# A vision tower's weight preparation and class row spread over its token, attention and last stages, with VectorE scaling the quantised weights' tiles

## What was changed

`weight_phase` and `split_phase` are gone. The projections' weights and the class token's layer norm are loaded and turned in `token_phase`, behind its last products. The class token's query, key, value and the scales are computed in the first steps of the attention pipeline. In that pipeline w1 and w3 are quantised in 16 turns of 64 rows of each, one turn every two steps: VectorE finds the maximum in the even step and scales and rounds (by an added constant) in the odd one, with the clipping left out; ScalarE subtracts the constant to bf16, and the result goes to DRAM. W_org, down and up are loaded in the pipeline's first eight steps, and ScalarE finds their maxima in its last eight. The class rows' block turns W_org on TensorE, splits all three weights into f16 pairs as it goes, loads the quantised weights back through transposing transfers, and uses the f16 pairs for the class rows' base product. The class rows' expert product moves to the last stage's first steps, and the last stage's rows are loaded after its first items. Buffers are shared accordingly.

```diff
+PAIR_SLOTS = (0, 1, 10, 11, 12, 13, 14, 15)
 # token_phase, SyncE behind store 1; TensorE, ScalarE and VectorE behind the last products
+                        for n, (rows_in, flat, _) in enumerate(tiles):
+                            sp.dma_start(flat..., rows_in).then_inc(s["flat"], 16)
+                pe.wait_ge(s["flat"], 16 * 5)
+                pe.wait_ge(s["staged"], groups)
+                for n, (_, flat, _) in enumerate(tiles):
...
+                    transpose_tile(pe, turned[n].rearrange("p (t k) -> p t k", t=KT), flat, ident).then_inc(s["flat_t"], 1)
+                for n in range(3):
+                    act.wait_ge(s["flat_t"], n + 1)
+                    act.activation(tiles[n][2], turned[n]..., ACT.Copy).then_inc(s["flat_out"], 1)
-def weight_phase(nc, w, ident, dram):
...
 # attend_phase, the pipeline over the items
+                    def quant_in(b, turn, k):
+                        if k == 0:
+                            after(sp, s["qw"], turn)
+                            for n, m in enumerate(("w1", "w3")):
+                                sp.dma_start(raw[64 * n:64 * n + 64, :], dram[m][bass.ds(turn * 64, 64), :]).then_inc(s["raw"], 16)
+                    def quant_out(b, turn, k):
+                        if k == 1:
+                            sp.wait_ge(s["qw"], turn + 1)
+                            for n, m in enumerate(("q1", "q3")):
+                                sp.dma_start(dram[m][bass.ds(turn * 64, 64), :], q16[64 * n:64 * n + 64, :]).then_inc(s["qstored"], 16)
-                    pipeline(sp, [(store_pair, -5), (load, 3), (turn_h, 1), (turn_l, 1), (store, -3), (reload, 0)], 8, 28)
+                    pipeline(sp, [(store_pair, -5), (load, 3), (turn_h, 1), (turn_l, 1), (store, -3), (reload, 0),
+                                  (ffn_in, 0), (bias_rows, 0), (quant_out, -1), (quant_in, 1)], 8, 28)
+                    def integers(b, turn, k):
+                        if k == 1:
+                            act.wait_ge(s["qbig"], turn + 1)
+                            after(act, s["qstored"], 32 * turn)
+                            act.activation(q16, raw, ACT.Copy, bias=-MAGIC).then_inc(s["qw"], 1)
+                    def sizes(b, turn, k):
+                        if isinstance(b, int) and b >= B - KT:
...
+                                act.activation(junk, w["ffn"][:, 2 + t, :], ACT.Abs, accum_out=topcol[:, t:t + 1]).then_inc(s["size"], 1)
-                                   (high, 2)], 8, 28)
+                                   (high, 2), (integers, 0), (sizes, -5)], 8, 28)
+                    def prepare(b, turn, k):
+                        if not isinstance(b, int) or b > 2:
+                            return
+                        if b == 0:
+                            class_row()
+                            low_weights(1)
+                        elif b == 1:
+                            score_weights()
+                        else:
+                            low_weights(2)
+                            bias_pieces()
+                    def quantum(b, turn, k):
+                        if k == 0:
+                            dve.wait_ge(s["raw"], 32 * (turn + 1))
+                            dve.tensor_reduce(wam[:], raw, X, ALU.max, apply_absolute_value=True).then_inc(s["wam"], 1)
...
+                            dve.reciprocal(winv[:], wsc[:]).then_inc(s["winv"], 1)
+                        else:
+                            dve.wait_ge(s["winv"], turn + 1)
+                            ts(raw, raw, winv[:], MAGIC, ALU.mult, ALU.add).then_inc(s["qbig"], 1)
+                    scales()
+                    low_weights(0)
-                    pipeline(dve, [(stats_1, -3), (o_low, -2), (low_1, -4), (keep, 0), (norm_a, 3), (residual, -2), (mean_out, -4),
-                                   (softmax, 0), (norm_o, -1), (x_low, 2)], 8, 28)
+                    pipeline(dve, [(stats_1, -3), (o_low, -2), (low_1, -4), (keep, 0), (norm_a, 3), (prepare, 3), (quantum, 0),
+                                   (residual, -2), (mean_out, -4), (softmax, 0), (norm_o, -1), (x_low, 2)], 8, 28)
 # attend_phase, the class rows
+                    for i in range(KT):
+                        for m, q in (("w1", "q1"), ("w3", "q3")):
+                            sp.dma_start_transpose(w[m][:, :, i * P:(i + 1) * P], dram[q][i * P:(i + 1) * P, :]).then_inc(s["wT"], 16)
+                    def org(kt):                                          # ScalarE
+                        act.wait_ge(s["orgt"], kt + 1)
+                        act.activation(w["org_tile"](kt, 0), turned[kt % 2][:], ACT.Copy, scale=scale[:, 0:1]).then_inc(s["ohigh"], 1)
+                    def org(kt):                                          # VectorE; rest(t) the same for down and up
+                        dve.wait_ge(s["ohigh"], kt + 1)
+                        dve.scalar_tensor_tensor(w["org_tile"](kt, 1), turned[kt % 2][:], scale[:, 0:1], w["org_tile"](kt, 0),
+                                                 ALU.mult, ALU.subtract).then_inc(s["olow"], 1)
-                            pe.matmul(y[:B, cols], xlcT[:, kt, :], w["org"][:, kt, cols], start=(kt == 0), stop=False)
+                            hi, lo = (w["org_pair"](kt, part, half) for part in range(2))
+                            pe.matmul(y[:B, cols], carried["xlcTh"][:, kt, :], hi, start=(kt == 0), stop=False)
...
-def split_phase(nc, w, ident, carried, xc_dram):
...
 # last_phase
                     def load_xt(b, turn, odd):
-                        sp.wait_ge(s["rows"], 80)
+                        sp.wait_ge(s["warm"], 1)
-                    pipeline(pe, [(down, 0), (base(0, 0, 2), 0), (linear1, -2), (base(0, 2, KT), 0), (logits, -1),
+                    pipeline(pe, [(down, 0), (base(0, 0, 2), 0), (linear1, -2), (base(0, 2, KT), 0), (class_turn, -1), (logits, -1),
                                   (base(1, 0, 4), 0), (turn_p, -1), (base(1, 4, KT), 0), (read_x, -1), (up(0), 0),
-                                  (read_c, -1), (up(1), 0), (linear2, -2)], 6, 28)
+                                  (read_c, -1), (up(1), 0), (class_up, 0), (linear2, -2)], 6, 28)
```

More of the change, by code:

```diff
@@ L117, in ps, with grid, product_grid @@
             return ctx.enter_context(nc.psum_tensor(name, shape, F32))
-        W = sb("tok_w", [P, T, B])
+        Q = w["quant"].rearrange("p s d -> p (s d)")
+        K = w["small"].rearrange("p s d -> p (s d)")
+        F = w["ffn"].rearrange("p s d -> p (s d)")
+        R = w["room"].rearrange("p s d -> p (s d)")
+        def grid(flat, start):
+            return flat[:, start:start + GROUP * WIDTH].rearrange("p (j k) -> p j k", j=GROUP)
+        def product_grid(flat, start):
+            return flat[:, start:start + GROUP * CHUNKS * B].rearrange("p (j a b) -> p j a b", j=GROUP, a=CHUNKS)
+        W = K[:, 0:T * B].rearrange("p (h b) -> p h b", h=T)
         Wswap = sb("tok_wswap", [P, T, B])
-        A1 = sb("tok_a1", [P, T, CHUNKS])
-        A2 = sb("tok_a2", [P, T, CHUNKS])
+        A1, A2 = (K[:, T * B + i * T * CHUNKS:T * B + (i + 1) * T * CHUNKS].rearrange("p (h a) -> p h a", h=T) for i in range(2))
         rate = sb("tok_rate", [P, T])
@@ L134, in token_phase @@
-        pw = sb("tok_pow", [P, T, 2], I32)
+        early = [R[:, i * 2 * T:(i + 1) * 2 * T].rearrange("p (h c) -> p h c", c=2) for i in range(7)]
+        ldt = early[0]
+        e = {n: early[1 + i] for i, n in enumerate(("k", "r", "q", "two", "dt"))}
+        pw = early[6].bitcast(I32)
         c = {n: sb("tok_c" + n, [P, 1]) for n in ("p", "half", "fl", "c", "sign", "gt", "sg", "og", "g255", "g768", "m")}
-        c2 = {n: sb("tok_d" + n, [P, 2, T]) for n in
-              ("x", "v", "k", "f", "t", "a", "em", "e1", "s", "s2", "ur", "ui")}
@@ L138, in token_phase @@
[L138 to L141, removed]
+        BLOCK = T * CHUNKS
+        b4 = {n: Q[:, i * BLOCK:(i + 1) * BLOCK].rearrange("p (h a) -> p h a", h=T)
+              for i, n in enumerate(("x", "v", "k", "f", "fc", "e", "s", "c", "er", "ei", "t"))}
+        at2, at1 = 11 * BLOCK, 11 * BLOCK + 12 * 2 * T
@@ L154, in token_phase @@
         full = [P, GROUP, CHUNKS, B]
+        cls, xT = w["quant"][:, 2, :], w["class_xT"]
+        tiles = [(dram["wqk"].rearrange("(h c) d -> h c d", c=2)[:, 0, :], w["flat_q"], w["wq"]),
+                 (dram["wqk"].rearrange("(h c) d -> h c d", c=2)[:, 1, :], w["flat_k"], w["wk"]),
+                 (dram["wv"], w["quant"][:, 4, :], w["wv"]),
+                 (dram["wo"].rearrange("(t p) h -> p t h", p=P), w["quant"][:, 5, :], w["wo"].rearrange("p (t k) -> p t k", t=KT)),
+                 (dram["wrouter"], w["quant"][:, 6, :], w["wrouter"])]
+        rawkeys = sb("tok_keys", [EXPERTS, P])
+        top2w, wm, wvec = sb("tok_top2w", [P, 2]), sb("tok_wm", [1, 1]), sb("tok_wvec", [1, 2])
+        ones_row = sb("tok_ones", [1, P])
+        st, mv, tick = sb("tok_st", [P, 2, 6]), sb("tok_mv", [P, 2]), sb("tok_tick", [P, 1])
```

(148 more changed lines are left out.)

854 lines of the change are left out of this document (381 added, 473 removed).

## The computation

```python
h = tok(log_dt, Lambda, x, 1024)                       # (32, 128, 1024): a sum over 64 states per channel
h = concatenate([cls_tok broadcast, h], axis=1)        # 129 rows for each of the 32 items; row 0 is the class row
h = h + attn(layernorm(h), Wqk, bqk, Wv, bv, Wo, bo)   # 8 heads of 16
h = h + ffn(layernorm(h), W_org, down, up, keys, Wq)   # base product + 8 experts of rank 64, softmax over experts per item
h = h + eta * (softmax(max - m @ m.T) @ m) + m  with m = layernorm(h)
h = h + quant_mlp(layernorm(h), w1, b1, w3, b3)        # both linears on int8-like values:
    # s = max(max|w| of a row / 127, 1e-8);  q = clip(round(w / s), -127, 127) * s   (the same for the activations)
```

## Baseline

| what | value |
|---|---|
| median of 3 runs | 2013.67 us (2008.14 to 2017.37) |
| profiled execution, its own time | 2014.32 us |
| span of its profile | 2012.3 us |
| TensorE busy | 1717.9 us (85% of the span) |
| VectorE busy | 1487.8 us (74%) |
| ScalarE busy | 827.8 us (41%) |
| mean granted TensorE clock | 0.881 of full speed |
| token stage | 0 to 224 us |
| weights, then class token | 224 to 304 us, 304 to 339 us |
| pipeline over items: attention | 339 to 768 us |
| class rows, then splitting | 768 to 849 us, 849 to 872 us |
| pipeline over items: last stage | 872 to 1971 us, its class rows to 2012 us |

### One profiled run, no edit

The page is one execution under the profiler, slowest core; times in us unless marked ns, Lnnn a source line. Parts: engine busy times, 40 slices in busy tenths (PEclk is TensorE's granted clock), DMA queues, the critical chain, the costliest instruction groups (busy, mean ns, idle before and its releaser), DMA issues. The chain is left out here.

```text
span 2012.3 us, 36473 instructions
## 1 busy us (share of the span) xinstructions
PE 1717.9 (85%) x13844; PEld 1139.5 (57%) x13844; DVE 1487.8 (74%) x3124; ACT 827.8 (41%) x1337; POOL 159.0 (8%) x278
## 2 busy tenths in 40 slices
PE   2678552999999995649999999999999999999853
PEld 1567442888888874225555555555555555655421
DVE  7999277578888874436778787878778787877754
ACT  6698362567767760122232322323232222323220
POOL 1000000112222210000000000000000000000000
PEclk7789756778888885869999999999999999999966
DMA  1143642567767754033242433324242433424110
GB/s 45 42 123 96 220 157 67 145 176 226 226 209 210 221 179 124 4 84 69 59 105 59 100 69 88 87 70 99 63 99 60 97 74 83 99 58 105 38 47 13
DMA packets 333643, 211.11 MB, mean 105 GB/s; under 512 B 282104, under 2 KB 303872, under 8 KB 333568
## 3 DMA queue, kind: packets, MB, share of 16 engines
q1 hardware_dynamic: 333264, 209.97, 39.7%
q10 hardware_dynamic: 304, 0.13, 0.0%
HBM read 75.50 MB, written 67.44 MB: 71 GB/s over the span
## 5 line engine op out<-in xcount | busy, mean ns | idle before, releaser
L1712 ACT ACTIVATE tw_q<-tw_yb 128x1024 bf16<-128x1024 f32 x32 | 33.8, 1057 | 430.8 <-DVE tw_yb L1499 430.8
L1593 PE MATMUL tw_h<-w_w,tw_qT 128*128 128x512 bf16 x512 | 119.8, 389 | 11.7 <-DMA tw_qT<-tw_q 6.1
L1661 PE MATMUL tw_h<-w_w,tw_q2T 128*128 128x512 bf16 x512 | 120.7, 391 | 10.4 <-DMA tw_q2T<-tw_q 10.4
L1570 PE MATMUL tw_ubank<-w_ffn 128*128 128x128 f16 x512 | 89.7, 223 | 39.4 <-DMA w_ffn<-xp_scratch 37.4
L919 PE MATMUL at_qkv<-at_xT,at_wpair 128*128 128x128 f16 x1024 | 94.1, 264 | 21.4 <-DMA at_xT<-w_ffn 21.4
L1724 POOL TENSOR_TENSOR tw_s<-tw_v,tw_mhalf 128x1 f32<-128x1 f32 x32 | 48.6, 1519 | 757.5 <-DVE tw_v L1510 757.5
L919 PEld LDWEIGHTS at_qkv<-at_xT,at_wpair 128*128 128x128 f16 x1024 | 89.0, 126 | 23.0 <-issue 20.8
L1684 ACT ACTIVATE tw_hb<-tw_hb 128x1024 f32<-128x1024 f32 x32 | 33.8, 1057 | 157.9 <-DVE tw_hb L1780 157.9
L1649 PE MATMUL tw_y<-w_ffn,tw_uTh 128*128 128x512 f16 x256 | 97.3, 380 | 0.0
L1583 PE MATMUL tw_y<-w_ffn,tw_xT 128*128 128x512 f16 x256 | 97.1, 379 | 0.0
L1582 PE MATMUL tw_y<-w_ffn,tw_xT 128*128 128x512 f16 x256 | 97.1, 379 | 0.0
(11 more groups left out here) (566 smaller groups left out, 5040.1 us busy)
## 6 DMA issues: line engine op xcount, KB each, us to landing
w_ffn<-x_scratch SPq DMA_DIRECT2D x64, 512.0 KB, 4.8
x_scratch<-tok_st SPq DMA_DIRECT2D x64, 256.0 KB, 4.3
x_scratch<-w_ffn SPq DMA_DIRECT2D x32, 512.0 KB, 2.8
xp_scratch<-w_ffn SPq DMA_DIRECT2D x32, 512.0 KB, 4.9
tw_x<-x_scratch SPq DMA_DIRECT2D x32, 512.0 KB, 4.4
out<-tw_ob SPq DMA_DIRECT2D x32, 512.0 KB, 4.9
wt_w<-in_L_ffn_w SPq DMA_DIRECT2D x16, 512.0 KB, 5.2
wt_org<-in_L_ffn_W_org SPq DMA_DIRECT2D x8, 512.0 KB, 3.6
```

What stands on the lines that cost most here:

```text
L1570: pe.matmul(ubank[:, j, :], hi, xT[odd][:, kt, :], start=(kt == 0), stop=False)
L1593: last = pe.matmul(h[:, cols], qT[:, kt, :], w["w1"][:, kt, cols], start=(kt == 0), stop=(kt == KT - 1))
L1661: last = pe.matmul(h[:, cols], q2T[:, kt, :], w["w3"][:, kt, cols], start=(kt == 0), stop=(kt == KT - 1))
```

## Expected

The change acts where no engine is the limit; in the attention pipeline TensorE is busy throughout. Sum: 2014 - 97 + 15 + 5 - 28 = 1909, with 3 us for the last stage about 1912 us, between 1880 and 1955 us.

## Timing with the edit

Run time went down by 4.4%.

The changed kernel takes 1922.83 us (median of 4 runs, 1919.92 to 1925.70) against 2011.93 us before (median of 4 runs, the three known ones among them). The ratio is 0.9555, with a 95% interval of 0.9527 to 0.9584. The profiled execution took 1921.32 us, its span is 1919.6 us.

| stretch | before, us | after, us | change |
|---|---|---|---|
| start to TensorE's first projection in the attention pipeline | 350.90 | 237.54 | -113.4 |
| from there to the first softmax | 11.3 | 15.8 | +4.4 |
| first eight steps, softmax to softmax | 102.2 | 122.3 | +20.1 |
| last 23 steps | 275.3 | 305.7 | +30.3 |
| last softmax to the class rows' block | 29.0 | 36.9 | +7.9 |

The account below looks back on a forecast made before the run.

Parts of the forecast that it names:

- about 97 us earlier: Ahead of the attention pipeline: weight and class token preparation leaves the path, so the first projection comes about 97 us earlier.
- The 7 us put down: Ahead of the attention pipeline: five turned tiles behind the last products come back as about 7 us.
- the 11 us assumed: Before the first transposed tile: VectorE's class token scales and score weights come back as some 11 us.
- it still fits: Attention pipeline: the quantisation moves under it, VectorE goes from 82% to 92% busy and still has room.
- 15 us: Attention pipeline: loads of w1, w3 and expert weights, with stores, share the transposed tiles' queue, costing 15 us.
- 5 us: Attention pipeline's drain: ScalarE's sixteen maxima cost 5 us.
- 28 us back: Class rows and splitting: splitting goes under the class rows, W_org's turning comes in; 28 us of their time returns.
- 3 us: Last stage: the class rows' steps cost 3 us; the earlier start about pays for their expert product.
- every attention step 4 us longer: Rival, 32 attention steps: VectorE at 92% and crowded queue cost 128 us, ending about 2025 us; slower had 0.03.

## Looking back

### Why the prediction was right, and where its sum was off

The forecast was 1912 us, 102 us less than the 2014 us it started from; measured were 1922.83 us, a ratio of 0.9555 and 89 us less than before. The main cause is the one that was named: a serial stretch in which no item moved, 114 us of weight preparation and class token ahead of the attention pipeline, is gone, and TensorE's first projection comes at 237.5 us instead of 350.9 us. The merging of class rows and splitting gives another 41.5 us. The attention pipeline, with its fill and drain, takes 63 us longer than before. (Its steps are counted from one item's softmax to the next: 32 items, 31 steps.)

- *The serial stretch: "about 97 us earlier".* Right in kind, and too cautious. The 7 us put down for turning five weight tiles behind the token stage's products did not appear: that work ended at 223.2 us, and the next block began at 224.3 us, where the weight stage had begun before (224.2 us). The class token's scales cost less ahead of the first projection than the 11 us assumed, since that came 13.3 us after its block's start, against 12.3 us before. Part of that work moved behind it: from the first projection to the first softmax the time rose from 11.3 to 15.8 us. Net, 109 us.

- *The quantisation under the pipeline: "it still fits".* This step failed. It took VectorE's busy share, 82%, and added a quantisation turn (maximum, scaling and three small operations, every two steps) to reach 92% in steps of unchanged length. In the run the share stayed at 82% and the steps grew: 25.4 us of added VectorE work in the last 23 steps, 30.3 us of added time. Idle time between in-order waits was counted as room. It was TensorE that had none: busy throughout before, its next projection now waited, 8.8 us between 400 and 640 us, until VectorE had read out an earlier item's means, which it does behind the turn and the residual. With VectorE's turn cut to 16 of 1024 columns a late step fell from 13.29 to 12.68 us; with the quantisation's transfers out of the steps, to 12.49 us (in an execution 8.5 us faster than the median); with both cut, and the expert weights' loads narrowed too, to 11.92 us in one run, as before the change (11.97 us). Both parts thus cost, one behind the other: VectorE waits for an item's load, does its turn, writes the residual, and only then does SyncE go on to the next item's load, behind the quantisation's transfers. That load lands as fast as before (5.3 against 5.5 us) but is issued 3.3 us, not 1.3 us, behind the residual's own load. With the residual's load moved one step later, so that the other no longer waits for the residual, a step fell by 0.31 us, so this one link is not all of it; what joins the rest was not taken apart. In TensorE's time the 30.3 us are 13.4 us of idling and 16.9 us in which the same products took longer at a lower granted clock (0.83 instead of 0.89 of full speed); with all the cuts the clock was back at 0.90. That the idling lowered the clock fits the runs (where TensorE idled more it mostly stood longer at the lower level) and was not tested by itself.

- *"15 us" for the transfers, "5 us" for ScalarE's maxima in the drain.* The mechanism was named and its size was far off. The term of 15 us measured 20.1 us in the first eight steps and 30.3 us in the other 23, to which the turn's own work, put at nothing, belongs. In the first eight, narrowing the loads of W_org, down and up took away 17.3 us; but leaving out the quantisation's transfers took away 12.0 us, and issuing the residual's load a step later 12.2 us, with the bulk loads in place. These overlap, so the 17.3 us are not the loads' alone. The drain grew by 7.9 us; in it ScalarE spends 13.7 us on eleven maxima, the last of them ending 4.6 us behind its last other operation. No run took these out, so that share is read from the trace and not shown by a run.

- *Class rows and splitting: "28 us back".* It was 41.5 us. The 23 us of splitting vanished under the class rows' waits as said; the rest lies in the class rows' own work, of which the expert product has left the block (VectorE and ScalarE still do the splits, 35.5 and 19.0 us busy in 62 us).

- *The last stage: "3 us".* It was -0.6 us: TensorE's first product of an item came 6.1 us after the stage's first VectorE record instead of 13.0 us, and that gain is gone by the end of the stage, in which the class rows' expert product now stands; no run took this apart.

- *The way it could have gone wrong: every attention step 4 us longer.* It was the right place to look, and smaller: 1.3 us in the later steps and 2.5 us in the first eight.

The errors on the two sides partly cancelled: against the forecast, 12 us more were won in front, 13.5 us more in the class rows and 3.6 us more in the last stage, and 38 us more were lost in the pipeline's steps and its drain (58.3 us instead of 20 us). That the total came within 11 us is therefore in part luck.

### What to carry to other kernels

A stretch in which engines prepare while no item moves was worth nearly its whole length ahead of the pipeline (113 us), but 63 us came back in the pipeline: work put there is not free because an engine shows idle time. Where an engine's idle time is made of waits in order, charge added work in full to the step first (of the turn's 0.9 us a step, 0.61 us came back when it was cut), and look for the loop of waits (statistics, residual, load) that it enters. Put bulk loads where the transfer engines have room, or issue the load that the next item waits for ahead of what can wait: here narrowing the loads gave 17 us back in eight steps, and a change of order alone 12 us.

### What the runs showed that was not expected

- Moving VectorE's turn (1.9 and 0.7 us in even and odd steps) from the middle of a step to its end made the kernel slower by 1.6% (0.9705 against 0.9555): ScalarE, which rounds what VectorE has scaled, then waited some 5 us in every second step, and VectorE waited for ScalarE in turn.
- Issuing the residual's load one step later, with no work taken away, gave a ratio of 0.9445 against 0.9555, about 22 us; 12 us of it in the eight steps where the transfer engines' share was 0.91.
- TensorE's 13.4 us of idling in the last 23 steps came with 38 us more at the lower clock level, so that the loss of 30.3 us was more than twice the idle time. No run shows by itself that the one brought the other.
- The last stage's base products now read each weight row in four separate pieces of 128 columns; a product of 512 columns takes 379 to 380 ns, as with whole rows (379 ns).
